# Rotary attention slots: value products ahead of the transposes, copy of the transposed probabilities last on ScalarE

## The edit

In the slot of TensorE the block of the transposes (unit n-4) moves behind the output product and the products with the values (unit n-5), and stays ahead of the projections. In the slot of ScalarE the copy of the transposed probabilities (unit n-4) moves from ahead of the exponentials to the end, behind the exponentials and the biased copy of the values' product. The instructions, their operands and the semaphores stay as they are.

```diff
@@ scalar engine, slot @@
                 for it in c_items(n, first, drain):
                     item(*it)
-                u = c_unit(n, TURN_LAG, first, drain)
-                if u is not None:
-                    act.wait_ge(tp_full, T_.up("turn"))
-                    wait(act, pv_full, T_.now("turn", 2))
-                    nc.scalar.activation(probT[:, u % 2, :, :], psum[:, 4:6, 0:3 * P], ACT.Copy).then_inc(probT_ready, 1)
                 u = c_unit(n, SCORES_LAG, first, drain)
...
                     nc.scalar.activation(attT[:, u, :], pv_bank[:, 0:T], ACT.Identity, bias=vbT[:, u:u + 1]).then_inc(att_ready, 1)
+                u = c_unit(n, TURN_LAG, first, drain)
+                if u is not None:
+                    act.wait_ge(tp_full, T_.up("turn"))
+                    wait(act, pv_full, T_.now("turn", 2))
+                    nc.scalar.activation(probT[:, u % 2, :, :], psum[:, 4:6, 0:3 * P], ACT.Copy).then_inc(probT_ready, 1)
@@ tensor engine, slot @@
-                u = c_unit(n, TURN_LAG, first, drain)
-                if u is not None:
-                    pe.wait_ge(weighed, T_.up("turn"))
-                    wait(pe, probT_ready, T_.now("turn", 1))
-                    for hh in range(2):
-                        for k in range(3):
-                            last = nc.tensor.transpose(psum[:, 4 + hh, k * P:(k + 1) * P], prob[:, u % PB, hh, k * P:(k + 1) * P],
-                                                       t["ident"][:])
-                    last.then_inc(tp_full, 1)
                 if ("o", 0) in items:
...
                     last.then_inc(pv_full, 1)
+                u = c_unit(n, TURN_LAG, first, drain)
+                if u is not None:
+                    pe.wait_ge(weighed, T_.up("turn"))
+                    wait(pe, probT_ready, T_.now("turn", 1))
+                    for hh in range(2):
+                        for k in range(3):
+                            last = nc.tensor.transpose(psum[:, 4 + hh, k * P:(k + 1) * P], prob[:, u % PB, hh, k * P:(k + 1) * P],
+                                                       t["ident"][:])
+                    last.then_inc(tp_full, 1)
```

## The computation

```python
def _forward(x, theta, gamma1, gamma2, q_w, q_b, ...):
    xn = _rmsnorm(x, gamma1)                      # x: 256 x 128
    q = (xn @ q_w + q_b).reshape(b, s, H, HD).transpose(0, 2, 1, 3)   # H = 16, HD = 64
    k = (xn @ k_w + k_b).reshape(b, s, H, HD).transpose(0, 2, 1, 3)
    v = (xn @ v_w + v_b).reshape(b, s, H, HD).transpose(0, 2, 1, 3)
    q, k = _rope(q, theta), _rope(k, theta)
    scores = jnp.einsum('bhqd,bhkd->bhqk', q, k) * scale
    scores = jnp.where(causal, scores, -jnp.inf)
    attn = jax.nn.softmax(scores, axis=-1)
    ctx = jnp.einsum('bhqk,bhkd->bhqd', attn, v)
    attn_out = ctx.transpose(0, 2, 1, 3).reshape(b, s, H * HD) @ o_w + o_b + xn
    ...                                           # experts
```

## Baseline

| | before |
|---|---|
| median of 3 runs | 1863.51 us (1862.8 to 1864.06) |
| profiled execution | 1860.35 us, span 1858.5 us |
| rotary stage, by the transposes of L1753 | first starts at 1186.8 us, last at 1573.7 us |
| busy over the span | PE 1605.7 us, DVE 1124.9, ACT 907.7, POOL 557.1 |
| busy in one batch (1288.50 to 1336.70 us, 48.20 us) | PE 44.28 us, DVE 27.69, ACT 24.17, POOL 35.65 |

### Profiler output for the unedited kernel

The page is one execution under the profiler, slowest core; times in us unless marked ns, Lnnn a source line. Parts: engine busy times, 40 slices in busy tenths (PEclk is TensorE's granted clock), DMA queues, the critical chain, the costliest instruction groups (busy, mean ns, idle before and its releaser), DMA issues. The chain is left out here.

```text
span 1858.5 us, 34338 instructions
## 1 busy us (share of the span) xinstructions
PE 1605.7 (86%) x11021; PEld 853.1 (46%) x11045; DVE 1124.9 (61%) x2537; ACT 907.7 (49%) x1614; POOL 557.1 (30%) x690
## 2 busy tenths in 40 slices
PE   2676776799999989999999998888989898499999
PEld 1343443244444444444444443566666665344444
DVE  4655532668676776868677783555555554355554
ACT  1333333166665657666666666344554454133443
POOL 4001003030201203030302000677787776033331
PEclk9888886699999999999999999899999998699999
DMA  4212113413133323223122310000000000000001
GB/s 111 67 38 67 36 35 80 84 69 54 26 87 47 94 46 94 45 86 55 50 59 39 87 32 2 8 1 0 0 0 0 0 1 1 7 18 18 21 21 35
DMA packets 88405, 75.15 MB, mean 40 GB/s; under 512 B 24724, under 2 KB 78388, under 8 KB 87348
## 3 DMA queue, kind: packets, MB, share of 16 engines
q1 hardware_dynamic: 88276, 73.44, 17.9%
HBM read 42.73 MB, written 30.42 MB: 39 GB/s over the span
## 5 line engine op out<-in xcount | busy, mean ns | idle before, releaser
L1153 DVE TENSOR_REDUCE b_chunk_max<-psum 128x1 f32<-128x400 f32 (+1 forms) x1024 | 545.4, 570 | 217.2 <-PE psum L1368 209.2
L1291 ACT ACTIVATE b_prob<-psum 128x1024 f32<-128x1024 f32 (+1 forms) x416 | 425.6, 1023 | 256.9 <-PE psum L1405 249.3
L1368 PE MATMUL psum<-k_stack,q_stack 128*128 128x400 bf16 (+1 forms) x1024 | 321.0, 347 | 30.6 <-DMA k_stack<-b_k_scratch 11.1
L1405 PE MATMUL psum<-q_stack,k_stack 128*128 128x256 bf16 (+1 forms) x1664 | 255.2, 276 | 17.5 <-issue 17.2
L1377 PE MATMUL psum<-b_prob,b_v_aug 128*32 128x256 f32 (+1 forms) x3328 | 268.0, 394 | 2.6 <-PE psum L1320 1.7
L1405 PEld LDWEIGHTS psum<-q_stack,k_stack 128*128 128x128 bf16 (+1 forms) x1664 | 146.5, 100 | 138.4 <-issue 72.1
L1566 POOL TENSOR_SCALAR c_prob<-c_prob,c_rec 128x128 f32<-128x128 f32 (+1 forms) x256 | 192.5, 769 | 10.9 <-POOL c_kT L1575 10.1
L2049 DVE TENSOR_TENSOR e_hg<-e_gl,e_gate 128x512 f32<-128x512 f32 x128 | 128.0, 1018 | 109.2 <-ACT e_gl L2030 73.6
L1368 PEld LDWEIGHTS psum<-k_stack,q_stack 128*128 128x128 bf16 x1024 | 100.0, 98 | 200.8 <-DVE b_chunk_max L1153 171.2
L1649 DVE SCALAR_TENSOR_TENSOR c_turned<-psum,c_bias,c_tab 128x256 f32<-128x256 f32 x256 | 106.2, 477 | 122.7 <-PE psum L1782 122.7
L2030 ACT ACTIVATE e_gl<-psum,b1T 128x512 f32<-128x512 f32 x128 | 87.9, 687 | 140.0 <-PE psum L2077 110.4
(11 more groups left out here) (213 smaller groups left out, 1973.7 us busy)
## 6 DMA issues: line engine op xcount, KB each, us to landing
k_stack<-b_k_scratch SPq DMA_DIRECT2D x32, 600.4 KB, 10.3
b_k_scratch<-b_kparts SPq DMA_DIRECT2D x7, 1200.8 KB, 4.4
b_k_scratch<-b_kparts SPq DMA_DIRECT2D x7, 800.5 KB, 6.1
b_ctx<-in_ctx SPq DMA_DIRECT2D x8, 576.0 KB
e_w<-in_L_ffn_re_w SPq DMA_DIRECT2D x62, 64.0 KB, 1.8
a_scratch<-a_parts SPq DMA_DIRECT2D x16, 192.0 KB, 2.1
k_stack<-a_scratch SPq DMA_DIRECT2D x16, 192.0 KB, 4.6
q_stack<-b_q_scratch SPq DMA_DIRECT2D x32, 96.0 KB, 2.2
```

The source lines that it names most:

```text
L1153: nc.vector.tensor_reduce(out=chunk_max[:, half, q, column4(hh), c:c + 1], in_=psum[:, 2 + u % 2, 0:w], axis=AX.X, op=ALU.max).then_inc(ma ...
L1291: nc.scalar.activation(prob[0:k, buf, :].rearrange("p (a c) -> p a c", a=2), psum[0:k, 4 + 2 * buf:6 + 2 * buf, :], ACT.Exp, scale=HD ** - ...
L1368: nc.tensor.matmul(psum[:, 2 + u % 2, 0:hi - lo], queries_of(qst, h, slice(q * P, q * P + P)), keys_of(kst, h, slice(lo, hi)), start=True, ...
L1405: lastmm = nc.tensor.matmul(psum[0:k, 4 + 2 * buf + hh % 2, (hh // 2) * T:(hh // 2) * T + T], keys_of(kst, h, slice(n * P, n * P + k)), qu ...
```

## On the chip

The edit saved 1.6% of the run time.

The kernel after takes 1833.34 us (median of 4 runs, 1830.28 to 1834.63) against 1863.78 us of before beside it. The ratio is 0.9837, interval 0.9823 to 0.9852: 30.4 us less.

A forecast was written before the change was run, and what follows sets the result against it. The prediction took a nearly full TensorE, idle mainly where transposes wait for GpSimd's weighting, as the rotary stage's bound. Saving 2.95 us in each of 8 batches, 23.6 us, it predicted 1840 us, range 1830 to 1850.

The forecast's parts named there:

- the forecast's sum: Rotary stage: 2.95 us saved a batch, over 8 batches, 23.6 us in all.
- The wait for GpSimd shrinks by the work put ahead of it: TensorE ahead of the transposes: 0.87 us of products with the values goes into a wait totalling 35.0 us over the stage.
- Slot 5's wait goes whole, and slot 6's too, since the norm behind the output product starts earlier: TensorE, slots 5 and 6: waits of 0.80 and 1.30 us vanish, as output product, norm and GpSimd's weighting come earlier.
- Slots 2 and 3 together lose 0.85 us: TensorE, slots 2 and 3: linked waits of 0.45 and 2.16 us shrink by about 0.85 us together; some 1.8 us stays.
- 2.95 us a batch: Rotary stage: the saving claimed for one batch from the waits of slots 5, 6, 2 and 3, which total 4.71 us.
- Nothing counted back for the slow stretch behind slot 3's wait, since most of the wait stays: Slot 3's transposes run at 1.54 us instead of 0.87 after the long wait; no gain counted for that.
- Times 8 batches: Rotary stage: the saving of 2.95 us a batch was taken for 8 batches, 23.6 us.
- ScalarE's order was priced at no more than 3.9 us: Scores waiting for exponentials: up to 3.9 us may go too, as the exponentials no longer stand behind the copy.
- The rival, a copy that comes too late for the next products with the values (1892 us): ScalarE's copy, now last: 0.81 us bare in all 64 slots adds 52 us against 24 gained, 1892 us; a small chance.
- A batch was said to take 48.20 us with TensorE busy for 44.28: Rotary stage: TensorE is the nearly full engine, busy 44.28 of a batch's 48.20 us, idle almost only ahead of the transposes.

## Review

### Why the forecast of 1840 us came out near, and where it was off

The rotary stage handles one batch after another. A batch is worked off in eight slots. In each, TensorE does scores, transposes of the probabilities, products with the values and projections, each for another pair of heads; slot 5 also holds the output product of the batch before. A delay is the time that the start of a block is late against the same block in a slot without a wait.

The main cause: before, TensorE stood still ahead of the transposes, waiting for GpSimd's weighting of the probabilities (35.0 us of idle time listed over the stage, 5.52 us of delay a batch). The change puts the products with the values, and in slot 5 the output product, into that time, and 2.95 us a batch of the delay goes. That the waiting is what was paid for is shown by leaving out three of the four instructions of GpSimd's weighting (called the light weighting here): the old order then takes 1807.14 us, 55 us less, and old and new order differ by only 0.6 us. Those 55 us are 7.16 us a batch, of which the 5.52 us of delay and 1.54 us more are accounted for: the latter because TensorE ran slower behind the long wait of slot 3, where transposes, products and projections took 5.07 us (1327.86 to 1332.93) against 3.53 us in slot 2 (1320.92 to 1324.45). The change takes 30.4 us of the 55, where the forecast's sum took 23.6.

- **The wait for GpSimd shrinks by the work put ahead of it: right.** With the values alone ahead the kernel took 1842.73 us, with the output product alone ahead 1845.50, with both 1833.34, and the savings a batch add up: 2.09 + 1.76 = 3.85 us, 3.78 measured for both.
- **Slot 5's wait goes whole, and slot 6's too, since the norm behind the output product starts earlier: right.** The weighting that slot 6 waits for hangs on the output product: it ended 9.75 us after the start of that product before and 9.77 us after it in the new order, and only TensorE's work in between grew. With the output product alone ahead slot 6's listed wait fell from 1.30 to 0.66 us, with the values alone ahead to 0.52, with both to nothing. The forecast took 0.80 + 1.30 us from the listed idle time; the delays were 0.96 and 1.47 us. Both are zero after.
- **Slots 2 and 3 together lose 0.85 us: the step that was off.** They had 2.93 us of delay and keep 2.57, so 0.36 went. The forecast had rightly seen that the weighting of slot 3 starts from the scores of slot 2, and that one block of products, 0.80 us, comes into this stretch, but it took the chain as fixed in length. It grew from 8.58 us (1319.22 to 1327.80) to 9.01 us (1311.03 to 1320.04), by VectorE's norm scaling (0.99 to 1.20 us) and the weighting (2.98 to 3.19 us), which takes back 0.43 of the 0.80 us.
- **2.95 us a batch: met only because errors cancelled.** The delays that went are 0.96 + 1.47 + 0.16 + 0.36 = 2.95 us: slots 2 and 3 gave 0.49 less than forecast, slots 5 and 6 gave 0.33 more, as the delays were longer than the listed idle time, and slot 1 gave 0.16 that no list showed. A batch became shorter by more than that, 3.78 us. The new order itself is worth 0.57 us of it, as the two kernels with light weighting show (44.00 and 43.43 us a batch in the old and the new order), and where TensorE's clock did not fall, in two of the five batches, another 0.45 us: 2.95 + 0.57 + 0.18 = 3.70 us in the mean. Both terms were missing in the forecast.
- **Nothing counted back for the slow stretch behind slot 3's wait, since most of the wait stays: right.** It cost 1.54 us before. After, slot 3 took 3.99 us (1320.09 to 1324.08) against 2.53 us in slot 2 (1313.01 to 1315.54), 1.46 us more, in three of the five batches.
- **Times 8 batches: too many.** All four waits came in six batches only; the first batch only fills the pipeline, and the last has no next one whose norms it computes. By the parts of the stage the gain is 18.9 us in five batch distances, 3.3 us up to the first output product, 4.5 us in the tail and 2.6 us in the last output product, which ran 3.84 us where it had run 6.40: 29.2 us. The last term followed TensorE's granted clock (0.58 before, 1.00 after), and with the light weighting it was the old order that ran 3.84 us and the new one 6.31. So it is not shown to be the order's, and the forecast had no such term: for the total it is luck.
- **ScalarE's order was priced at no more than 3.9 us: wrong as a reading of what it is for.** Those scores' waits stayed (3.0 us), and ScalarE's order alone changes nothing (1862.87 us, ratio 1.0004). But with TensorE's order alone the kernel took 1850.86 us: the copy at the head of ScalarE's slot waited for transposes that now come later, held up the exponentials, and the scores waited 27.7 us for those. The copy's move turns 12 us of gain into 30. The forecast left this dependence unseen, because both halves came together.
- **The rival, a copy that comes too late for the next products with the values (1892 us): it occurs, but only at the end.** It cost 4.0 us in three waits, all in the last slots of the stage, where no projections stand between.
- **A batch was said to take 48.20 us with TensorE busy for 44.28: misread.** That was a window shorter than a batch; a batch took 51.16 us, and from 1239 to 1494 us TensorE was busy for 231.41 of 255.00 us. There was more idle time than the sentence said.

What is left for GpSimd to cost is 3.95 us a batch (47.38 less 43.43): the 2.57 us of slot 3, and behind it either the 1.46 us of the slow stretch or, at full clock, a wait of 1.12 us in slot 4. A run that moves the power of the norm behind the weighting was not tried.

### What to carry to other kernels

Where an engine with a fixed program waits at one place, put work ahead of the wait whose operands are already there, and look for the chains that start at that work: what it feeds starts earlier as well (slot 6 gained from slot 5's output product). Waits that share a chain, as those of slots 2 and 3, shrink together, by no more than the work that newly comes in between its start and its end: here 0.36 us for the two, and the wait of slot 3 alone grew. When a block moves later in one engine's program, move its consumer later in the other's too: here the copy, ahead of exponentials that didn't need it, brought 17.5 us of the 30.

### What the runs showed of the hardware that was not expected

**The clock behind a wait.** Granted clock and busy time, in the columns PE, PEld, DVE, ACT, POOL busy, then PEclk, DMA share, GB/s; first before, up to the end of slot 3's wait and from there on, then after, behind the same wait in one batch and in a later one:

```profile
1322.00:1327.80 5.80, 3.70 (x26) 2.35 (x22) 5.04 (x18) 2.61 (x10) 4.10 (x7) 1.00 0.00 0
1327.80:1331.50 3.70, 3.64 (x16) 2.58 (x17) 0.00 (x0) 2.06 (x8) 3.25 (x7) 0.54 0.00 0
```

```profile
1320.00:1324.00 4.00, 3.91 (x14) 2.88 (x14) 0.00 (x0) 1.59 (x4) 3.56 (x7) 0.63 0.00 0
...
1415.10:1418.60 3.50, 3.43 (x23) 2.61 (x24) 0.78 (x2) 1.57 (x4) 3.06 (x7) 1.00 0.00 0
```

After an idle time of 2.16 us (before) or 2.50 us (after) the clock stood at 0.54 and 0.63, that is at 1.2 GHz for most of those 3.7 and 4.0 us; after 2.49 us in a later batch it stayed at 2.4 GHz. What the slow clock costs is less than it looks: the projections ran 3.35 us instead of 1.89, yet the batch was only 0.45 us longer (47.55 against 47.10), because at full clock TensorE arrived early and waited 1.12 us for GpSimd in slot 4:

```profile
1420.88 0.87 PE L1770 MATMUL psum<-ident,c_prob 128*128 128x128 f32 x6 [1.12 <-POOL c_prob L1566]
```

The last output product shows the same two levels, in the last row before and after; it ran 6.40 and 3.84 us:

```profile
1578.40:1584.80 6.40, 6.37 (x32) 6.21 (x32) 0.00 (x0) 0.00 (x0) 0.00 (x0) 0.58 0.01 3
```

```profile
1551.60:1555.50 3.90, 3.81 (x32) 3.65 (x32) 0.00 (x0) 0.04 (x1) 0.00 (x0) 1.00 0.02 4
```

**VectorE and GpSimd side by side.** In slots 2 and 3 the same two instructions of VectorE's norm scaling took 0.99 us before and 1.20 us after, and the same weighting on GpSimd 2.98 and 3.19 us, with the other engine at work in both cases. With the light weighting, where GpSimd is less often at work, one such instruction took 316 to 343 ns over five batches; with the full weighting it took 316 to 755 ns before and 380 to 890 ns after. Another instruction of VectorE shows it more plainly, before and then after:

```profile
1299.69 0.73 POOL L1575 TENSOR_TENSOR c_kT<-c_turned 128x256 f32<-128x256 f32 x1
...
1299.80 0.77 DVE L1602 TENSOR_SCALAR an_all<-an_cur 128x256 f32 x1
```

```profile
1292.86 0.73 POOL L1575 TENSOR_TENSOR c_kT<-c_turned 128x256 f32<-128x256 f32 x1
...
1293.77 0.29 DVE L1602 TENSOR_SCALAR an_all<-an_cur 128x256 f32 x1
```

Begun 0.11 us into GpSimd's sum it took 0.77 us and ended 0.15 us behind that sum; begun between two instructions of GpSimd it took 0.29 us. So the order on TensorE can change what an instruction of VectorE costs, by what it meets on GpSimd. The Trainium skill (SBUF — State Buffer, section "SBUF: two separate sides") says that VectorE and GpSimd share a pair of ports as an exclusive lock: whichever starts first, an instruction of VectorE in a 2-port mode (or one with two inputs in SBUF, against a GpSimd instruction that reads SBUF) or one of GpSimd, holds the pair for the whole instruction, and the other is blocked. The 0.77 and 0.29 us agree with that, though no view here shows the mode in which VectorE ran. That the two differences of 0.21 us in slots 2 and 3 come from this lock is argued and not shown.

**Neighbours on TensorE.** The projections take 1.73 us from their start to the next start behind the transposes (1298.24 to 1299.97 after), and 1.83 behind the products with the values (1306.39 less 1304.56 where only the output product is ahead). That is 0.10 us a slot by the trace, 0.8 us a batch, of which the light kernels show 0.57.
